# Two blocks of state-space scans between an embedding gate and a lattice of experts: fed steps, opening, last stage and gate products rearranged

## The chip, the cores and the metric

One NeuronCore of one Trainium2 chip. The time is that of one execution on the device, in microseconds. Its engines, as the profile names them: PE (TensorE, matrix products), DVE (VectorE), ACT (ScalarE), POOL (GpSimd) and SP (SyncE, which only issues DMAs here). Each runs its own list of instructions in order; they wait for one another by semaphores that count up.

## What is computed

Two sequences of 1024 tokens, 64 features each, all float32. Cut to what matters:

```python
vec, g = embedding[ids], gates[ids]                      # a gather of 2048 rows
frac = g * 1e9 - floor(g * 1e9)
h = vec * ((arange(64) < g) + frac / 1e9 * tanh(g))
xl = layernorm(layernorm(h))
x1, x2 = xl @ w1.T + b1, xl @ w2.T + b2                  # viewed as (8, 128, 64)
xc = conv1d(x1, width 3)
xf, xb = mamba(xc), flip(mamba(flip(xc)))                # two layers each
    # a layer: xi, z = rms(x) @ W; xi = silu(conv4(xi)); delta = softplus(..); B, C = ..
    # h_t = exp(delta A) h_{t-1} + delta xi B;  y = sum(h C) + D xi;  x += (y silu(z)) @ outw.T
h = h + (layernorm([xf, xb] @ down.T) * x2) @ w3.T + b3 + xl_in
xn = layernorm(h)
scores = softmax(top6(xn @ gate_w.T))                    # of 64 experts
h = h + layernorm(xn + sum_k scores_k (xn @ lattice_k) @ out_w.T + out_b)
```

## The kernel before

**Units and steps.** The two layers of the two directions are four blocks; a block has two batches. A (block, batch) pair is a *unit* `(i, b)`, eight in all, and each has 16 *steps*: a step scans 128 lanes (8 channels times 16 states) over 1024 times. `run_slots` (L186) writes the order for every engine: for each slot `s`, `slot(cur, prev, nxt, s)` does the step's own work, `prepare` makes the inputs of the next unit (its `xi`, `dl`, `uu`, B, C), `normalise` its norm, `second` (at slots in `SECOND_AT`) what the second batch of the first block still needs, `settle` and `close` the work behind the layers. Blocks 1 to 3 run in a loop of the device (`Fori`), the first nine slots and the last block are written out.

**A step.** SP spreads a group of `dl` from HBM over the partitions (L573). ACT makes the decay `exp(dl A)` (L1004). PE spreads `uu` from `stack` into PSUM `u_pair` (L1732), VectorE multiplies it by B (L1347) and scans (L1365). POOL multiplies the states by C (L689). PE sums them over states, four steps at a time (`sum_states`, L1708). A *fed* step takes another way: SP spreads `uu` from HBM into the state buffer `hst` (L563), POOL multiplies by B (L694), ACT writes the decay into PSUM, and VectorE only scans (L1361). `FED` (L80) says which steps: 3 and 11 of a unit, only 11 in the first unit, 3, 7, 11 and 15 in the last. The fed load is issued three slots ahead, POOL's product two. All waits count: `hc_summed` says how many steps are summed and so which of the eight state buffers are free.

**POOL's and SP's share of preparing.** POOL adds `dl` (L507, `prepare` slot 6), makes `uu` (L511, slot 7), `lo` (L516, slot 10) and the norm (L484). SP stores `dl` (slot 7) and `uu`, and moves `hi` (slot 10) and `lo` (slot 11) into `stack`. `d_mat`, the diagonal of D, is made by VectorE at step 2 of each block (L1334).

**Opening.** SP issues all loads in a row, POOL 16 gathers of 128 rows in four groups `q`. For each group VectorE makes the mask and `h` (`mask_start`, `mask_rest`), centres (`centre`), sums squares, and scales (`scale`); ACT makes squares, tanh and the inverse roots (`scale_of`, `scale_of_hn`). PE turns the groups, makes x1, x2 and the convolution. ACT's `norm_root` (L799) gives `r_ready`; VectorE then makes `xn_pk` in two halves (L1282). ACT loads the SiLU table (L850), makes `xi`, loads the exp/log table, and makes `abs`, exp and log of the step sizes. `direct` (L1549) spreads dl and uu of the first steps out of SBUF without the way over `stack`. Six filler products (`DUMMIES`) stand ahead of the turns. POOL's six additions to `h` and `hn` (L667) stand behind the gathers.

**Last stage.** Behind the layers: `close(b, k)`, k = 1 to 17, is the down projection, its norm, w3, the second norm, the gate's logits, the six largest and the softmax (k 11, 12), their turn (13), high and low parts (14), and the tokens (15 to 17). For b=0 it lies beside the last unit's steps (`CLOSE_AT`), for b=1 between the 64 *lattice products* `m` (`CLOSE_DVE`, `CLOSE_PE`). A lattice product is a feature times a score, made by VectorE (five in eight, L1481) or POOL (three in eight, L723) into a ring of six, which PE multiplies by the lattice (`use_product`, L1903). `spread_scores(r)` and ACT's `keep_scores(r)` give the scores of eight products. `end(b, k)` is the output projection, last norm and sum.

## Time and profile before

| | |
|---|---|
| median of 3 runs | 631.49 us (629.78 to 634.05) |
| the profiled execution | 630.71 us, its span 628.9 us |
| busy, share of the span | DVE 548.8 us (87%), POOL 487.3 (77%), PE 442.1 (70%), ACT 326.5 (52%) |
| granted TensorE clock | 0.865 of full speed, mean |
| DMA | 107.95 MB, 172 GB/s in the mean |

The span goes from the first to the last instruction. Busy time of an engine does not say what bounds a stage: the table of windows and the waits do. "Idle before, releaser" is how long the engine had stood and what ended it.

### The profile page before, as it was taken

What the parts mean: (1) busy time and instruction counts of PE and PEld (TensorE: products, weight loads), DVE (VectorE), ACT (ScalarE), POOL (GpSimd) and SP (SyncE); (2) the same over time, 40 slices, a digit from 0 to 9 for tenths busy, and PEclk for the clock granted to TensorE, in tenths of its full rate; (3) what the DMA queues carried; (4) which work ended last, traced back from release to release, by engine and by line L of the source; (5) the groups of instructions that cost most, each with busy time, mean ns of one, the idle gap of its engine ahead of it and who ended that gap; (6) DMA issues with size and microseconds to landing.
All of it is one profiled execution on the core that took longest, in us unless ns stands there. A gap on an engine that the chain in (4) does not pass through costs nothing.

```text
span 628.9 us, 6285 instructions
## 1 busy us (share of the span) xinstructions
PE 442.1 (70%) x1780; PEld 172.3 (27%) x1780; DVE 548.8 (87%) x503; ACT 326.5 (52%) x446; POOL 487.3 (77%) x232
## 2 busy tenths in 40 slices
PE   4488856866658668665865856875698347879975
PEld 2245311221222123121322312221253113223422
DVE  5567986999999989999998999999989998598592
ACT  1468785575476548547654864677546311321201
POOL 5432749979987998998799889979979857447762
PEclk9689998788798788999777798877889856989989
DMA  7704959977986996899499879958988894083000
GB/s 120 80 1 123 238 145 261 215 171 203 244 188 169 267 242 173 221 221 222 133 267 226 197 200 227 231 138 227 244 207 221 200 208 112 0 206 79 1 18 18
DMA packets 34470, 107.95 MB, mean 172 GB/s; under 512 B 6416, under 2 KB 8464, under 8 KB 34320
## 3 DMA queue, kind: packets, MB, share of 16 engines
q1 hardware_dynamic: 33936, 107.16, 69.7%
q0 software_dynamic: 512, 0.53, 2.2%
q8 instruction: 10, 0.16, 0.1%
q14 instruction: 12, 0.10, 0.1%
HBM read 89.85 MB, written 9.44 MB: 158 GB/s over the span
## 4 chain that ended last, share of the span: by engine, by line
issue 25%; DVE 20%; PE 20%; POOL 19%; DMA 8%; ACT 4%; SPq 2%; DVEq 1%; POOLq 0%; ACTq 0%
POOL arena L689 13%; PE u L1903 7%; DVE u L1347 6%; DVE arena L1365 6%; DMA arena<-dl_hbm 4%; DMA uu_hbm<-arena 2%; PE y L1708 2%; POOL arena L662 2%; DMA arena<-in_table,idx_u 1%; POOL arena L694 1%; POOL arena L507 1%; PE low_bank L1649 1%; PE u L1732 1%; DVE arena L1361 1%; POOL lo L516 1%
## 5 line engine op out<-in xcount | busy, mean ns | idle before, releaser
L689 POOL TENSOR_TENSOR arena<-arena 128x1024 f32<-128x1024 f32 x128 | 301.3, 2367 | 48.5 <-DVE arena L1365 37.7
L1365 DVE TENSOR_TENSOR_SCAN arena<-arena,u 128x1024 f32<-128x1024 f32 x111 | 253.8, 2287 | 17.9 <-ACT arena L1004 6.4
L1004 ACT ACTIVATE arena<-arena,a_cur 128x1024 f32<-128x1024 f32 x109 | 124.7, 1147 | 102.6 <-DMA arena<-dl_hbm 102.2
L1732 PE MATMUL u<-stack,sel 128*128 128x512 f32 x214 | 99.1, 549 | 111.6 <-DVE arena L1365 104.0
L1347 DVE TENSOR_TENSOR u<-u,arena 128x1024 f32<-128x1024 f32 x111 | 134.2, 1209 | 3.7 <-PE u L1554 2.0
L1732 PEld LDWEIGHTS u<-stack,sel 128*128 128x128 f32 x214 | 39.5, 219 | 192.2 <-DVE arena L1365 153.0
L1708 PE MATMUL y<-arena,cst 128*32 128x512 f32 x512 | 80.7, 733 | 14.2 <-POOL arena L689 14.1
L1903 PE MATMUL u<-arena 128*64 128x512 f32 x256 | 62.5, 632 | 3.6 <-DVE arena L1481 3.5
L723 POOL TENSOR_TENSOR arena<-arena 128x1024 f32<-128x1024 f32 x12 | 28.4, 2376 | 19.3 <-PE u L1903 19.3
L1361 DVE TENSOR_TENSOR_SCAN arena<-u,arena 128x1024 f32<-128x1024 f32 x17 | 38.6, 2273 | 4.5 <-POOL arena L694 4.5
L694 POOL TENSOR_TENSOR arena<-arena 128x1024 f32<-128x1024 f32 x17 | 40.2, 2366 | 0.0
L723 POOL TENSOR_TENSOR arena<-arena,hn 128x1024 f32<-128x1024 f32 x12 | 28.8, 2417 | 14.2 <-PE u L1903 9.2
L1527 PE MATMUL p_bank<-arena 64*128 64x512 f32 x56 | 31.9, 694 | 6.9 <-ACT arena L777 6.9
L1481 DVE TENSOR_TENSOR arena<-arena,y 128x1024 f32<-128x1024 f32 x20 | 23.6, 1216 | 10.0 <-PE u L1903 6.1
L1527 PE MATMUL low_bank<-arena 64*128 64x512 f32 x56 | 31.9, 694 | 0.0
L1004 ACT ACTIVATE u<-arena,a_cur 128x1024 f32<-128x1024 f32 x17 | 19.0, 1117 | 24.7 <-DVE arena L1365 18.3
L516 POOL TENSOR_TENSOR lo<-arena,hi 128x1024 fp32r<-128x1024 f32 x8 | 18.9, 2366 | 12.2 <-ACT hi L879 12.2
L1903 PEld LDWEIGHTS u<-arena 128*64 128x64 f32 x256 | 17.6, 142 | 39.4 <-issue 30.0
L1708 PEld LDWEIGHTS y<-arena,cst 128*32 128x32 f32 x512 | 13.5, 126 | 53.5 <-issue 29.2
L1481 DVE TENSOR_TENSOR arena<-arena,u 128x1024 f32<-128x1024 f32 x20 | 23.5, 1213 | 4.2 <-ACT hn L1095 1.7
L507 POOL TENSOR_TENSOR arena<-arena 128x1024 f32<-128x1024 f32 x7 | 16.6, 2366 | 7.0 <-ACT arena L965 7.0
L662 POOL DMA_INDIRECT arena<-in_table,idx_u x16 | 15.3, 957 | 8.1 <-issue 4.6
(379 smaller groups left out, 697.9 us busy)
## 6 DMA issues: line engine op xcount, KB each, us to landing
arena<-dl_hbm SPq DMA_DIRECT2D x126, 512.0 KB, 5.6
arena<-uu_hbm SPq DMA_DIRECT2D x17, 512.0 KB, 6.6
arena<-x_hbm SPq DMA_DIRECT2D x16, 512.0 KB, 11.3
dl_hbm<-arena SPq DMA_DIRECT2D x8, 512.0 KB, 4.5
stack<-hi SPq DMA_DIRECT2D x16, 256.0 KB, 7.0
stack<-lo SPq DMA_DIRECT2D x16, 256.0 KB, 6.2
uu_hbm<-arena SPq DMA_DIRECT2D x8, 512.0 KB, 6.0
wraw<-in_wpack SPq DMA_DIRECT2D x4, 385.5 KB
```

Of the source, the lines that this page charges most:

```text
L689: nc.gpsimd.tensor_tensor(hst[t % H_RING], hst[t % H_RING], crep[unit[1]], ALU.mult).then_inc(hc_done, 1)
L694: nc.gpsimd.tensor_tensor(hst[(s + 2) % H_RING], hst[(s + 2) % H_RING], brep[cur[1]], ALU.mult) \
L723: nc.gpsimd.tensor_tensor(zring[m % ZRING], x, scores, ALU.mult).then_inc(z_pool, 1)
L1004: nc.scalar.activation(decay, dta[t % A_RING], ACT.Exp, scale=a_cur[:, g:g + 1]).then_inc(dta_ready, 1)
L1347: nc.vector.tensor_tensor(u_pair[s % 2][:, :], u_pair[s % 2][:, :], brep[b], ALU.mult) \
L1361: nc.vector.tensor_tensor_scan(hst[s % H_RING], u_pair[s % 2][:, :], hst[s % H_RING], 0.0, ALU.mult, ALU.add).then_inc(scan_done, 1)
L1365: nc.vector.tensor_tensor_scan(hst[s % H_RING], dta[s % A_RING], u_pair[s % 2][:, :], 0.0, ALU.mult, ALU.add).then_inc(scan_done, 1)
L1481: nc.vector.tensor_tensor(zring[m % ZRING], x, scores[:, :], ALU.mult).then_inc(z_dve, 1)
L1527: last.append(nc.tensor.matmul(banks[half][:, cols], w_xi[r_, at:at + DI], xn_pk[r_, tap + cols.start:tap + cols.stop], start=(tap == 0), ...
L1708: last = nc.tensor.matmul(y_bank[half][32 * q:32 * q + 32, :], cst[:, SUM + m * 32:SUM + (m + 1) * 32], hst[t % H_RING][:, half * H:(half ...
L1732: last = nc.tensor.matmul(u_pair[t % 2][:, half * H:(half + 1) * H], sel[:, SEL + g * P:SEL + (g + 1) * P], stack[b][:, o:o + H], start=Tr ...
L1903: last = nc.tensor.matmul(lat_bank[b][half * D:(half + 1) * D, :], lat[:, n * D:(n + 1) * D], zring[m % ZRING][:, half * H:(half + 1) * H] ...
```

## The change

What it does, by place:

- **Fed steps.** `FED` is (3, 7); the first unit has none; the last keeps its four. For every fed step but 3, load and POOL product are one slot earlier. The counters (`fed_no`, `fed_turn`, `driven_no`) follow. `uu` is stored at slot 9, `lo` moved at slot 12; the first unit's store of `uu` is gone.
- **Opening.** SP waits for gather group 1 before `blk` and `both`, for group 3 before `outw_last`, `sel`, `reside` and the rest of `wraw`. VectorE does `set_blocks` behind group 0, `scale(1)` ahead of `mask_start(2)`, and `centre(3)`, the squares and their sum behind `xn`. POOL's additions also wait for `xn_ready`. ACT copies `sel` in `second(1)` and `x2` behind `square(2)`; `turn_x` moves from slot 4 to 8. PE has two more filler products, `direct` reads the raw `sel`, and its products run step by step. `relu(1)` stands ahead of `step_sizes(0)`, and ACT's second `abs` waits for it.
- **`d_mat`** is made by ACT (`diagonal`) a unit ahead.
- **Last stage.** Other places for `close` (b=1) and `end`; `end(0, 5)` behind all products; in `close(1, 1)` forward and backward products ahead of the wait for `yz`, and `spread_scores(1)` ahead of the last product; ACT keeps scores 1, 3 and 6 earlier.
- **Gate products (k 12).** The mask, its product with the exponentials and their sums are kept in the free half of the logits' PSUM banks.
- **Tokens and outputs** (k 17, `end` 5): one fused multiply-add for each tile of 64 columns in place of a scaling and an addition over wider operands.

```diff
-SECOND_AT, PREP_AT = {0: (0,), 1: (1,), 2: (2,), 3: (3,), 4: (4,)}, {
+SECOND_AT, PREP_AT = {0: (0,), 1: (1,), 2: (2,), 3: (3,), 4: (4,), 8: (5,)}, {
-FED, FED_LAST = (3, 11), (3, 7, 11, 15)
+FED, FED_LAST = (3, 7), (3, 7, 11, 15)
...
-        CLOSE_DVE = {6: (YZ,), 9: (2,), 11: (5,), 15: (9,), 16: (11, 12), 20: (14,), 28: (17,)}
-        CLOSE_PE = {1: (YZ,), 3: (1,), 4: (3,), 7: (7,), 10: (10,), 16: (13,), 22: (15,)}
-        END_DVE, END_PE = {48: (4,), 50: (5,)}, {40: (0,), 42: (2,)}
+        CLOSE_DVE = {4: (YZ,), 9: (2,), 11: (5,), 15: (9,), 16: (11,), 19: (12,), 24: (14,), 30: (17,)}
+        CLOSE_PE = {0: (YZ,), 3: (1,), 4: (3,), 7: (7,), 10: (10,), 20: (13,), 25: (15,)}
+        END_DVE, END_PE = {48: (4,)}, {40: (0,), 42: (2,)}
...
             sp.wait_ge(blk_zero, 1)
+            sp.wait_ge(gathered[1], 16 * TC)
...
+            sp.wait_ge(gathered[GROUPS - 1], 16 * TC)
             sp.dma_start(outw_last[:, :], outw[(BLOCKS - 1) * P:BLOCKS * P, :]).then_inc(last_in, 16)
...
+                for f in (3, 4):
+                    if cur is not None and s + f in fed_steps(cur) and f == (3 if s + f == FED[0] else 4):
+                        n, g = step_no(cur, s + f), group_of(s + f)
+                        sp.wait_ge(hc_summed, n + 1 - H_RING)
...
             pool.wait_ge(row_in, 16)
+            pool.wait_ge(xn_ready, 1)
...
+            def diagonal(col_of_d, n):
+                nc.scalar.copy(d_col[:, :], reside[:, col_of_d]).then_inc(a_fetched, 1)
+                act.wait_ge(a_fetched, n)
+                nc.scalar.activation(d_mat[:, :], cst[:, IDN:IDN + P], ACT.Copy, scale=d_col[:, :]).then_inc(d_made, 1)
...
             sum_squares(2)
-            centre(3)
             scale(2)
-            dve.wait_ge(front[3], F_CEN)
-            nc.vector.tensor_tensor(part(o_b[1], 3), part(o_a[1], 3), part(o_a[1], 3), ALU.mult).then_inc(squared, 1)
-            sum_squares(3)
...
+            centre(3)
+            square(3)
+            sum_squares(3)
             scale(3)
...
-                    nc.vector.tensor_tensor(c_e[b], c_rest[b], c_e[b], ALU.mult).then_inc(gate_step, 1)
-                    dve.wait_ge(gate_step, g0 + 7)
-                    nc.vector.tensor_reduce(stat_of(b, 9), tiles(c_e[b]), AX_X, ALU.add).then_inc(gate_step, 1)
+                    for half, src in enumerate(prep_bank):
+                        dve.wait_ge(gate_step, g0 + 5 + half)
+                        nc.vector.tensor_tensor(src[:, TC * D:2 * TC * D], src[:, TC * D:2 * TC * D],
+                                                two_halves(c_e[b])[half], ALU.mult).then_inc(gate_step, 1)
...
+                    for half, src in enumerate(prep_bank):
+                        for c in range(TC):
+                            j = half * TC + c
+                            cols = slice((b * J + j) * D, (b * J + j + 1) * D)
+                            last = nc.vector.scalar_tensor_tensor(h[:, cols], src[:, c * D:(c + 1) * D],
+                                                                  stat_of(b, 2)[:, j:j + 1], h[:, cols], ALU.mult, ALU.add)
...
+            end(0, 5)
             end(1, 4)
             end(1, 5)
...
+            pe.wait_ge(front[1], F_MASK)
+            for _ in range(2):
+                nc.tensor.matmul(p_bank[:, :], ident, row[:, 0:H], start=True, stop=True)
...
-            pe.wait_ge(dt_abs, 2)
-            pe.wait_ge(first_relu, 2)
             for k, (dt, done) in enumerate(((first_dt, first_u), (dt_made, u_made))):
...
                 pe.wait_ge(done, 1)
-                for half in range(2):
-                    for t in range(2):
-                        last = direct(t, uu, bank[2 * t:2 * t + 2], k, (half,))[0]
+                pe.wait_ge(dt_abs, 2)
+                pe.wait_ge(first_relu, 2)
+                for t in range(2):
+                    last = direct(t, uu, bank[2 * t:2 * t + 2], k)[1]
...
-                    pe.wait_ge(yz_done, 2 * BLOCKS - 1 + b)
                     pe.wait_ge(set_step, SET_BLK)
                     nc.tensor.matmul(p_bank[:, :], fwd_blk[:, :], xs[:, x_at(0, b):x_at(0, b) + H], start=True, stop=False)
                     nc.tensor.matmul(p_bank[:, :], bwd_blk[:, :], x_turned[:, b * H:(b + 1) * H], start=False, stop=False)
+                    pe.wait_ge(yz_done, 2 * BLOCKS - 1 + b)
+                    if b:
+                        spread_scores(1)
```

## Rows read from the trace of the kernel before

**Rows 1.** Busy time by stage (windows: start:end, length, busy time and count by engine, granted clock, DMA share, GB/s).
```profile
0.00:57.35 57.35, 35.94 (x155) 23.12 (x156) 34.65 (x114) 28.14 (x57) 23.05 (x26) 0.88 0.43 65
...
130.80:478.00 347.20, 243.03 (x894) 89.34 (x896) 332.81 (x196) 210.98 (x257) 311.34 (x140) 0.85 0.86 211
...
523.50:629.00 105.50, 88.41 (x454) 33.37 (x452) 74.09 (x102) 18.44 (x43) 59.71 (x26) 0.92 0.23 54
```

**Rows 2.** Waits of VectorE, 100 to 523 us (waited for: us in total, times, longest).
```profile
DVE arena L1361 <- POOL arena L694: 4.5, 1, 4.5
DVE arena L1365 <- ACT arena L1004: 3.6, 4, 1.2
DVE u L1347 <- PE u L1732: 1.5, 3, 1.1
```

**Rows 3.** Timeline of VectorE, opening (start, us, instruction, idle before and its releaser).
```profile
21.78 0.17 DVE L1126 TENSOR_SCALAR small<-arena 128x4 f32<-128x4 f32 x1 [3.41 <-DMA arena<-in_table,idx_u]
...
39.57 1.49 DVE L1273 TENSOR_TENSOR arena<-arena 128x256 f32<-128x256 f32 x1
...
41.79 0.88 DVE L1282 SCALAR_TENSOR_TENSOR arena<-u,both,arena 128x256 f32<-128x256 f32 x2
...
57.35 2.29 DVE L1365 TENSOR_TENSOR_SCAN arena<-arena,u 128x1024 f32<-128x1024 f32 x1
```

**Rows 4.** Issue to landing: the 16 gathers, and (DMA view, opening) the slowest `blk` loads.
```profile
DMA to landing us min/median/max: 5.6/7.1/9.0
...
blk<-in_mpack SPq DMA_DIRECT2D x2, 16.0 KB, 6.1
```

**Rows 5.** Windows around the rise of TensorE's granted clock in the opening.
```profile
26.00:32.00 6.00, 4.86 (x18) 3.57 (x17) 3.92 (x15) 3.16 (x9) 1.43 (x2) 0.50 0.26 12
...
35.60:41.00 5.40, 4.21 (x15) 1.72 (x13) 4.12 (x10) 3.76 (x10) 1.32 (x1) 1.00 0.00 0
```

**Rows 6.** Timeline of ACT in the opening: end of the norm root, SiLU table, first `abs`.
```profile
40.25 0.63 ACT L804 ACTIVATE arena<-arena 128x512 f32<-128x512 f32 x1
...
42.53 1.28 ACT L850 ACT_TABLE_LOAD   x1
...
48.26 0.69 ACT L860 ACTIVATE arena<-u,bias 128x512 f32<-128x512 f32 x1
```

**Rows 7.** Groups of VectorE instructions by line and shape, whole run (count, busy us, mean ns).
```profile
L1347 DVE TENSOR_TENSOR u<-u,arena 128x1024 f32<-128x1024 f32 x111 | 134.2, 1209 | 3.7 <-PE u L1554 2.0 <-PE u L1732 1.5
...
L1334 DVE TENSOR_SCALAR d_mat<-cst,reside 128x128 f32<-128x128 f32 x4 | 4.9, 1222 | 0.0
```

**Rows 8.** Timeline of ACT in the first unit: the cast of `hi` for the second.
```profile
98.14 1.05 ACT L970 CAST hi<-arena 128x1024 fp32r<-128x1024 f32 x1 [4.19 <-POOL arena L511]
```

**Rows 9.** Timeline of POOL around the dl addition of a middle unit.
```profile
197.68 2.38 POOL L689 TENSOR_TENSOR arena<-arena 128x1024 f32<-128x1024 f32 x1 [1.12 <-DVE arena L1365]
200.02 2.36 POOL L507 TENSOR_TENSOR arena<-arena 128x1024 f32<-128x1024 f32 x1
```

**Rows 10.** Timeline of VectorE, last unit and last stage.
```profile
498.69 0.60 DVE L1394 MAX8 top<-p_bank 128x8 f32<-128x64 f32 x4
...
538.54 1.22 DVE L1481 TENSOR_TENSOR arena<-arena,y 128x1024 f32<-128x1024 f32 x1 [3.83 <-ACT arena L1095]
...
555.04 2.07 DVE L1415 TENSOR_TENSOR arena<-arena 128x512 f32<-128x512 f32 x1
...
558.10 1.75 DVE L1421 TENSOR_TENSOR lo<-arena,small 128x512 f32<-128x512 f32 x1
...
601.74 2.56 DVE L1457 TENSOR_TENSOR hi<-hi,small 128x256 f32<-128x256 f32 x1
```

**Rows 11.** Timeline of TensorE, last stage (each product of a group is four matmuls).
```profile
559.91 0.63 PE L1509 MATMUL p_bank<-cst,lo 128*64 128x128 f32 x4 [3.60 <-DVE lo L1421]
...
575.00 7.09 PE L1903 MATMUL u<-arena 128*64 128x512 f32 x32
...
605.95 7.67 PE L1903 MATMUL u<-arena 128*64 128x512 f32 x28 [3.54 <-DVE arena L1481]
```

More of the change, by code:

```diff
@@ L109, in fed_steps @@
     if isinstance(unit[0], int) and unit == (0, 0):
-        return FED[1:]
+        return ()
     return FED_LAST if isinstance(unit[0], int) and unit == (BLOCKS - 1, 1) else FED
-def fed_place(unit, s):
-    steps = fed_steps(unit)
-    return steps.index(s) + len(FED) - len(steps[:2])
 def fed_no(unit, s):
-    return 4 * unit[0] + (2 * unit[1] + fed_place(unit, s))
+    return 4 * unit[0] + (2 * unit[1] - 1 + fed_steps(unit).index(s))
 def fed_turn(unit, s):
-    k = fed_place(unit, s)
-    return k % 2, 2 * unit[0] + (unit[1] + k // 2 + k % 2)
+    k = fed_steps(unit).index(s)
+    return k % 2, 2 * unit[0] + (unit[1] + k // 2)
 def driven_no(unit, s):
-    before = sum(k <= s for k in fed_steps(unit))
-    first = isinstance(unit[0], int) and unit == (0, 0)
-    return 2 * (STEPS - 2) * unit[0] + ((STEPS - 2) * unit[1] + s + (1 if first else 2) - before)
+    done = s + 1 - sum(k <= s for k in fed_steps(unit))
+    if isinstance(unit[0], int) and unit == (0, 0):
+        return done
+    return 2 * (STEPS - 2) * unit[0] + ((STEPS - 2) * unit[1] + 2 + done)
 def first_no(i, b):
@@ L509, in pool_share @@
                 eng.wait_ge(dt_made, w + 1)
-                eng.wait_ge(uu_stored, 16 * w)
+                if not (isinstance(w, int) and w == 1):
+                    eng.wait_ge(uu_stored, 16 * (w - 1))
                 ops.tensor_tensor(uu, dl, xi[b], ALU.mult).then_inc(u_made, 1)
@@ L689, in slot @@
                 nc.gpsimd.tensor_tensor(hst[t % H_RING], hst[t % H_RING], crep[unit[1]], ALU.mult).then_inc(hc_done, 1)
-                if cur is not None and s + 2 in fed_steps(cur):
-                    k, turn = fed_turn(cur, s + 2)
-                    pool.wait_ge(uu_spread[k], 16 * turn)
-                    nc.gpsimd.tensor_tensor(hst[(s + 2) % H_RING], hst[(s + 2) % H_RING], brep[cur[1]], ALU.mult) \
-                        .then_inc(fed, 1)
+                for f in (2, 3):
+                    if cur is not None and s + f in fed_steps(cur) and f == (2 if s + f == FED[0] else 3):
+                        k, turn = fed_turn(cur, s + f)
+                        pool.wait_ge(uu_spread[k], 16 * turn)
+                        nc.gpsimd.tensor_tensor(hst[(s + f) % H_RING], hst[(s + f) % H_RING], brep[cur[1]], ALU.mult) \
+                            .then_inc(fed, 1)
             def normalise(unit, s):
@@ L893, in second @@
                 if k == 1:
+                    act.wait_ge(sel_in, 16)
+                    nc.scalar.copy(sel[:, :], sel_raw).then_inc(sel_done, 1)
                     act.wait_ge(conv_made, 2)
@@ L1252, in _, with square @@
             set_up()
+            def square(q):
+                dve.wait_ge(front[q], F_CEN)
+                nc.vector.tensor_tensor(part(o_b[q // 2], q), part(o_a[q // 2], q), part(o_a[q // 2], q), ALU.mult) \
+                    .then_inc(squared, 1)
             mask_start(0)
@@ L1257, in _ @@
             sum_squares(0)
+            set_blocks()
             mask_start(1)
@@ L1316, in _ @@
             relu(0)
+            relu(1)
             step_sizes(0)
-            relu(1)
             inputs(0)
@@ L1423, in close @@
+                    for half, src in enumerate(prep_bank):
+                        nc.vector.tensor_tensor(tiles(two_halves(c_gw[b])[half]), tiles(src[:, TC * D:2 * TC * D]),
+                                                stat_of(b, 10)[:, half * TC:(half + 1) * TC].unsqueeze(2)
+                                                .to_broadcast([P, TC, D]), ALU.mult).then_inc(gate_step, 1)
                 if k == 14:
@@ L1547, in convolve, with direct @@
                 last.then_inc(conv_made, 1)
-            def direct(t, src, dst, k, halves=(0, 1)):
+            def direct(t, src, dst, k):
                 side, g = divmod(group_of(t), NG // 2)
```

132 lines of the change are left out of this document (61 added, 71 removed).

## The prediction

> **What bounds the kernel now.** I read the table by stage first [rows 1]. Between 130.8 and 478 us VectorE is busy 332.8 of 347.2 us: the scan steps run one behind another, and nothing but VectorE work itself can shorten them. In the opening (0 to 57.35 us, where the first scan starts) it is busy 34.7 of 57.4: a chain over all engines. After the last scan (523.5 us on) TensorE leads with 88.4 of 105.5. So an edit is worth its VectorE time in the middle, and at the two ends what it takes from a chain. The waits of VectorE in the scan stage [rows 2] are few: 4.5 us once for POOL's fed product, 3.6 for ACT's decays, 1.5 for TensorE.
>
> The sum is made against the profiled execution, 630.7 us with a span of 628.9. The median of the runs shown, 631.5, is 0.8 above it.
>
> **Opening.** VectorE starts on gather group 1 at 21.78 after 3.41 idle [rows 3]. Its last gather was issued at 12.92; the shortest issue to landing is 5.6 and the longest 9.0 [rows 4], and the weight loads (`blk`, `sel`, `reside`) are queued beside them. The change holds these loads back until groups 1 and 3 have landed, so I take the short landing: 18.4. That is also when VectorE is through with group 0, which has `set_blocks` behind it. 3.4 us less. The price: the eight `blk` and `both` issues (about 0.65 each) now start at 18, and with a landing of 4.4 to 6.1 [rows 4] they end at 27 to 29, later than the 25.8 at which the features would be ready. So x1 starts at about 27 instead of 30.71.
>
> TensorE's granted clock is 0.50 from 26 to 32 us, the 1.2 GHz level, after a pause, and 1.00 from 35.6 on [rows 5]. Two filler products straight behind the first six, and turns that come 3.4 us sooner, leave hardly a pause, so I take the high level for x1, x2 and the convolution: 4.9 us from the start of x1 to its end instead of 6.9. ACT now does two `keep_x2` copies (1.45) behind the tanh, which waits for gather group 3 (last issue 22.92, landing at about 28.3). The squared convolution starts at 32.0 instead of 37.6, and `r_ready` comes at 35.3 instead of 40.88 [rows 6]: 5.6 less.
>
> Then comes what speaks against the change. `centre(3)`, `square(3)` and `sum_squares(3)` now follow `xn`, but ACT's `scale_of(3)` and `scale_of_hn(1)` still stand ahead of its SiLU table load. Before, that load began 1.65 us after `r_ready` [rows 6]. Now: VectorE's two halves of `xn` (to +1.2), 0.41+0.17+0.42 for `centre(3)`, 0.42, 0.42, and 1.0 for ACT: load at +4.2. Moreover POOL's six additions to `h` and `hn` now wait for `xn_ready` and begin in the same moment; a VectorE operation with all its operands in SBUF took 1.49 instead of 0.42 beside one [rows 3]. If three of them wait, the load begins at +7. The second SiLU waited 1.0 us for TensorE before, so ACT reaches the first `abs` 0.8 to 3.5 us later counted from `r_ready` (before: 48.26, 7.4 behind it). I take 3.1, because POOL's three b=0 operations have nothing to wait for but `xn_ready`. `abs` at 35.3+7.4+3.1 = 45.8, 2.5 sooner.
>
> From there to the first scan: `direct` no longer waits for the second `abs` before the dl products, and both halves of step 0 come before step 1 (of 3.8 us of products in a row, the last 0.6 are no longer waited for); about 1.2 less, with 0.2 for ACT waiting on `relu(1)` counted. Opening together 3.7 less; bounds: nothing (gathers land as before) and 6.5 (no contention).
>
> **First unit.** Step 11 is no longer fed: its product of 1.21 us is back [rows 7], the wait of 4.5 [rows 2] goes. It does not go whole: ACT casts `hi` at 98.14 only after 4.19 us of waiting for POOL [rows 8], and the decay of step 11 is behind it, ready at 100.8; the scan began at 102.83. 2.1 less. Against it `turn_x` (four copies of 0.62) now stands ahead of step 10's decay: 0.6 more. Net 1.5; bounds 3.3 and -1.
>
> **Middle units.** `d_mat` leaves VectorE: four operations, 4.9 us busy [rows 7], of which the next product began 1.34 later each in the loop and 0.56 in the first unit, 4.5 in all. They were 1.42 instead of 0.2 to 0.3 because POOL was at work; on ACT a 128x128 scaling took 0.40 and hides in its idle time (60 waits for dl loads). The other fed step moves from 11 to 7. VectorE's work stays the same. POOL has it ahead of the dl addition instead of behind: it waited 1.12 us before step 5's product and then added dl at 200.02 [rows 9]; two such gaps hold the 2.37, so dl comes on time and everything behind it (`lo`, `xn`) comes 2.4 sooner. The 3.6 us of late decays stood where POOL and SP were behind (steps 13, 14); with `lo` sooner and its move one slot later SP waits less. I take 3.0 of 3.6+0.4; bounds 0 and 4.0. SP's fed load at slot 3 waits for the sums of the unit before, which were there at about 182 when slot 3 began at 182.9; ACT's wait for scan 5 holds it 1.3 us, with 3.5 until it is needed: nothing on the path.
>
> **b=0 gate chain, beside the last unit.** `L1415` with one operand in PSUM is two of 0.42 instead of 2.30; `L1417` and `L1421` 0.16 longer each. VectorE is the bound there: 1.4 less.
>
> **Last stage.** (1) The last state sums come one product sooner, forward and backward products are made ahead of the wait for `yz`, `spread_scores(1)` and its copies come first: step 8's product, which VectorE began at 538.54 after 3.83 idle [rows 10], can begin at 536.1. (2) For b=1, `L1415` 2.07 and `L1421` 1.75 beside POOL [rows 10] become two of 0.42 each: 2.2 less. TensorE waited 3.60 for `L1421` and then ran its next products at 1.8 instead of 0.89 [rows 11]. With `close(1, 12)` three products later it still waits 2 to 3 us, at product 19. Worked through, product 19 starts at 558.8 where product 16 started at 561.04: 2.2+3x0.89, less 1.1 for the turn that now comes behind it, 3.8; for the slow restart that may stay I take 3.0. (3) `end(0, 5)` leaves the product loop. VectorE spent 598.8 to 604.7 on it, of which `L1457` 2.56 [rows 10]; TensorE waited 3.54 and then took 7.67 for seven products [rows 11], against 0.89 each at the high clock, 6.2. 3.5+1.4 = 4.9 less, because nothing else is late: POOL needs 7.1 per eight products, VectorE 5.8, TensorE 7.1 plus 0.7 for the scores. (4) At the very end `L1457` and `L1463` (1.76) become eight of 128x64.
>
> For such small operations the trace has four MAX8 of 128x64 in 0.60 [rows 10]; two such groups, 1.2, so 0.5 less at the end and 0.8 and 0.3 in `close(b, 17)`, which the waits cover.
>
> The Trainium skill (VectorE: DVE Perf Modes, the section on the TRN2 errata) says against this that many small tiles pay the fixed latency per tile, (N+151)/0.96 ns: eight of 64 columns are 1.8 us by that estimate, 0.1 more than before, not 0.5 less; the MAX8 row does not bear that out.
>
> Last stage 3.0+4.9+0.5 = 8.4; bounds 3 and 12.
>
> **Sum.** 3.7+1.5+4.5+3.0+1.4+8.4 = 22.5; 630.7-22.5 = 608.2, at the median's height **609**. With the bounds of the terms not all on one side, 601 to 616.
>
> **Rivals.** *A: the opening gives nothing.* Gathers land as late as now, or the late `blk` and the late table load take all back. For it: the load behind `sum_squares(3)` is certain. 613. *B: the last stage stays.* TensorE is bound by another wait (POOL needs 7.1 of every 7.8 us, or VectorE at product 19), only 2 of the 8.4 come: 615; with A and without the 3.0 us of decays 622, with the gate terms short as well up to 628. *C: slower.* Fed step 7 is late: SP stands at slot 3 for the sums of 16 steps, the dl loads stand behind it, and VectorE waits in each of the seven units that have a fed step 7 what it waited once for a fed product, 4.5. 31.5-22.5 makes 9 more, 640; from 3.2 us per unit on it decides. Against it: the sums were there 1 us ahead, and the load (6.6 to landing) has until 193. *D: the opening's edits don't do what they say* (the fillers don't hold the clock, ACT is the bound all along): 2 of its 3.7 us are lost, 611, inside the forecast's own range.
>
> **Chances.** Forecast 0.57, A 0.14, B alone 0.13, A and B together 0.10, C 0.06. The range 601 to 621 takes in A and B and leaves out the last two and a little below. 1% of this kernel, 6.3 us, is what a measurement can tell: faster 0.85, within 0.09, slower 0.06.
>
> **What would show it.** Right: VectorE's first gather wait ends near 18.4, first scan near 53.6; clock 1.00 from 20 to 41; the SiLU load 5 to 7 us behind `r_ready`; no `d_mat` on VectorE; no wait for L694; decays never late in the loop; TensorE without a gap from product 20 to the end. Wrong: `blk` landing after 30; a wait of SP before the fed load; VectorE waiting for `fed`; a gap of over 4 us before product 19; small operations of 0.2 us each.

## The result, and the profile after

The changed kernel takes 612.35 us (median of 4 runs, 610.84 to 614.0) against 631.86 us for the kernel before on the same chip: ratio 0.9691, 95% interval 0.9649 to 0.9733. Forecast were 609 us and a range of 601 to 621, with faster as the likeliest sign. The profiled execution took 612.03 us, its span is 610.2; before it was 628.9. All medians and ratios here are of executions in the chip's usual state; one execution of d1 below (620.33 us) was in its slower state and is left out.

The table by stage shows the change where it was forecast, but not in the forecast shares. Cut at the first scan, at the scan of step 3 of unit (0, 1), and at the last scan, the lengths are:

```
                          before   changed   difference   forecast
to the first scan          57.35     59.04        +1.7        -3.7
first unit                 74.59     73.12        -1.5        -2.0
middle (to last scan)     389.27    381.19        -8.1        -8.4
last scan to the end      107.69     96.85       -10.8        -8.4
```

Of the prediction's 4.5 for `d_mat`, about 0.5 belongs to its operation in the first unit and is counted there. Of the kernel before there is one trace only, so how far its stages move from one execution to the next is not known; for the changed code the traces below show it.

The windows of the changed kernel (start:end, length, then busy time and count of each engine, TensorE's granted clock, DMA share, GB/s), to be held against [rows 1]:

```profile
0.00:59.04 59.04, 39.16 (x158) 24.49 (x158) 34.62 (x113) 26.60 (x55) 22.96 (x26) 0.91 0.45 64
130.00:460.00 330.00, 237.53 (x831) 83.24 (x832) 319.42 (x187) 208.28 (x257) 302.81 (x136) 0.83 0.91 215
515.60:610.20 94.60, 85.02 (x452) 33.10 (x450) 69.72 (x124) 18.47 (x43) 59.11 (x26) 0.93 0.27 64
```

In the last stage TensorE is now busy 85.0 of 94.6 us: its busy time fell by 3.4, and its idle time from 17.1 to 9.6. In the opening VectorE is as busy as before (34.6 us against 34.7) in a longer stretch, so there the time went into waits.

VectorE's timeline behind the norm root of the changed kernel (start, us, instruction, idle before and its releaser) answers to [rows 3]:

```profile
38.47 0.21 DVE L1292 SCALAR_TENSOR_TENSOR arena<-u,both,arena 64x3 f32<-64x3 f32 x1 [1.78 <-ACT arena L802]
38.71 0.88 DVE L1295 SCALAR_TENSOR_TENSOR arena<-u,both,arena 128x256 f32<-128x256 f32 x2
39.51 0.41 DVE L1173 TENSOR_REDUCE small<-h 128x4 f32<-128x256 f32 x1
39.95 1.07 DVE L1175 TENSOR_SCALAR small<-small 128x4 f32<-128x4 f32 x1
41.05 1.22 DVE L1177 TENSOR_TENSOR arena<-h,small 128x256 f32<-128x256 f32 x1
42.31 1.37 DVE L1267 TENSOR_TENSOR arena<-arena 128x256 f32<-128x256 f32 x1
43.71 0.42 DVE L1181 TENSOR_REDUCE small<-arena 128x4 f32<-128x256 f32 x1
```

ACT in the same stretch; `r_ready` comes at the end of L802, 38.37 (before 40.88, [rows 6]):

```profile
37.74 0.63 ACT L802 ACTIVATE arena<-arena 128x512 f32<-128x512 f32 x1
44.17 0.30 ACT L735 ACTIVATE small<-small,eps 128x4 f32<-128x4 f32 x1 [5.80 <-DVE small L1181]
...
45.15 1.28 ACT L852 ACT_TABLE_LOAD   x1
...
49.36 0.69 ACT L864 ACTIVATE arena<-u,bias 128x512 f32<-128x512 f32 x1 [0.35 <-PE u L1603]
```

And TensorE. It waited for `blk`, ran x1 and x2 slowly, and was slow again in the step products (L1603, 1.99 before) after ACT's idle time had stopped it twice:

```profile
24.27 1.09 PE L1534 MATMUL u<-cst,arena 128*64 128x128 f32 x8 [0.44 <-DVE arena L1185]
28.82 1.71 PE L1553 MATMUL u<-arena,blk 128*128 128x512 f32 x2 [3.46 <-DMA blk<-in_mpack]
30.33 1.92 PE L1556 MATMUL u<-arena,blk 128*128 128x512 f32 x2
...
45.22 1.09 PE L1534 MATMUL low_bank<-cst,arena 128*64 128x128 f32 x8 [2.14 <-DVE arena L1185]
47.28 3.75 PE L1603 MATMUL u<-arena,w_dt 128*128 128x256 f32 x8 [0.97 <-ACT arena L856]
```

Its granted clock in these stretches (same columns as the windows above): 0.50 is the 1.2 GHz level.

```profile
28.80:30.40 1.60, 1.57 (x3) 0.70 (x4) 0.80 (x6) 0.00 (x0) 0.00 (x0) 0.63 0.41 86
30.40:32.20 1.80, 1.80 (x4) 0.72 (x3) 0.00 (x0) 1.46 (x5) 0.00 (x0) 0.50 0.86 345
45.20:46.40 1.20, 1.09 (x8) 0.85 (x8) 1.20 (x3) 1.20 (x1) 1.11 (x2) 0.96 0.00 0
47.20:51.00 3.80, 3.72 (x9) 3.04 (x10) 1.42 (x2) 3.37 (x5) 0.39 (x1) 0.50 0.00 0
```

In the last stage, TensorE around product 19, where [rows 11] had a wait of 3.60 and slow products behind it, and VectorE's last work:

```profile
549.18 1.08 PE L1929 MATMUL u<-arena 128*64 128x512 f32 x4
551.24 1.08 PE L1929 MATMUL u<-arena 128*64 128x512 f32 x4 [0.98 <-DVE arena L1499]
552.25 0.63 PE L1528 MATMUL p_bank<-cst,lo 128*64 128x128 f32 x4
```

```profile
595.08 3.98 DVE L1479 SCALAR_TENSOR_TENSOR lo<-hi,small,h 128x64 f32<-128x64 f32 x8
604.31 0.76 DVE L1466 TENSOR_TENSOR arena<-u,row 128x256 f32<-128x256 f32 x2 [5.26 <-ACT arena L1085]
...
606.10 1.66 DVE L1479 SCALAR_TENSOR_TENSOR lo<-arena,small,h 128x64 f32<-128x64 f32 x8 [0.38 <-ACT small L1094]
```

Behind product 19 TensorE has no gap any more; `end(0, 5)` (595.08) lies beside it and holds nobody.

### The profile page after: what moved, and what is told of

Same layout as the page of the kernel before. It is cut to its first block, busy times and chain, and to the rows that moved or that the text cites. A ratio compares the mean times of both kernels' runs of the same rounds, so it can differ in the third digit from the quotient of the medians.

```text
span 610.2 us, 6316 instructions
## 1 busy us (share of the span) xinstructions
PE 448.4 (73%) x1786; PEld 173.1 (28%) x1786; DVE 539.0 (88%) x524; ACT 328.4 (54%) x454; POOL 484.3 (79%) x231
## 4 chain that ended last, share of the span: by engine, by line
DVE 27%; issue 27%; PE 23%; POOL 10%; DMA 5%; ACT 5%; DVEq 1%; SPq 1%; POOLq 0%; ACTq 0%
DVE u L1359 13%; PE u L1929 8%; DVE arena L1377 6%; POOL arena L686 6%; DVE arena L1373 3%; DMA stack<-lo 2%; PE y L1730 2%; DMA arena<-dl_hbm 1%; PE p_bank L1546 1%; POOL arena L507 1%; POOL arena L658 1%; PE u L1756 1%; ACT arena L1013 1%; DMA arena<-in_table,idx_u 1%; POOL arena L502 1%
## 5 line engine op out<-in xcount | busy, mean ns | idle before, releaser
L1013 ACT ACTIVATE arena<-arena,a_cur 128x1024 f32<-128x1024 f32 x110 | 125.8, 1147 | 102.4 <-DMA arena<-dl_hbm 102.1
L1756 PE MATMUL u<-stack,sel 128*128 128x512 f32 x216 | 103.7, 567 | 98.4 <-DVE arena L1377 83.0
L1756 PEld LDWEIGHTS u<-stack,sel 128*128 128x128 f32 x216 | 41.1, 225 | 187.2 <-DVE arena L1377 136.6
L1929 PE MATMUL u<-arena 128*64 128x512 f32 x256 | 59.3, 607 | 1.0 <-DVE arena L1499 1.0
L1373 DVE TENSOR_TENSOR_SCAN arena<-u,arena 128x1024 f32<-128x1024 f32 x16 | 36.4, 2273 | 0.0
L1730 PEld LDWEIGHTS y<-arena,cst 128*32 128x32 f32 x512 | 12.1, 119 | 47.2 <-issue 28.7
L1671 PE MATMUL p_bank<-arena,wraw 128*128 128x512 f32 x28 | 16.5, 673 | 10.2 <-ACT arena L991 10.1
```

What stands on the lines that cost most here:

```text
L1013: nc.scalar.activation(decay, dta[t % A_RING], ACT.Exp, scale=a_cur[:, g:g + 1]).then_inc(dta_ready, 1)
L1373: nc.vector.tensor_tensor_scan(hst[s % H_RING], u_pair[s % 2][:, :], hst[s % H_RING], 0.0, ALU.mult, ALU.add).then_inc(scan_done, 1)
L1730: last = nc.tensor.matmul(y_bank[half][32 * q:32 * q + 32, :], cst[:, SUM + m * 32:SUM + (m + 1) * 32], hst[t % H_RING][:, half * H:(half ...
L1756: last = nc.tensor.matmul(u_pair[t % 2][:, half * H:(half + 1) * H], sel[:, SEL + g * P:SEL + (g + 1) * P], stack[b][:, o:o + H], start=Tr ...
L1929: last = nc.tensor.matmul(lat_bank[b][half * D:(half + 1) * D, :], lat[:, n * D:(n + 1) * D], zring[m % ZRING][:, half * H:(half + 1) * H] ...
```

## The experiments

The theory: the opening's loss comes from the order behind `xn` (centre(3) to sum_squares(3) behind it, POOL's additions beside them, ACT's SiLU load behind both), and the rest of the gain from where the prediction put it. The rivals: the late `blk` loads and the clock ahead of `r_ready`; a middle bound by DMA. Each kernel is the changed one with one edit, unless said; its ratio is to the kernel before, run beside it. The changed kernel itself has 0.9691 (0.9649 to 0.9733) above and 0.9734 (0.9702 to 0.9767) when it was run again (a0), so a difference of 2 or 3 us in the whole time settles little, and the edits to the opening are read by stage. The code is cut; `...` marks what is left out.

**e1_adds_free**, POOL's additions not held:

```diff
-            pool.wait_ge(xn_ready, 1)
```

> The changed kernel, but POOL's six additions to h and hn no longer wait for xn_ready. Theory (the opening lost its gain behind xn, where the SiLU table load stands 6.8 us behind r_ready): in the changed kernel centre(3)'s tensor_scalar, its addition and square(3) took 1.07, 1.22 and 1.37 us beside POOL's b=0 additions; with these gone from there, the first two fall to 0.17 and 0.42, the square may stay beside the b=1 addition. SiLU load 1.7 us sooner (43.4), first scan near 57.2, about 610.6 us at the median's height. Rival (what was lost was lost ahead of r_ready, by the late blk loads): the additions now run beside the masks of groups 2 and 3, r_ready stays at 38.4 or gets later, first scan within 0.5 of 59.04.

609.75 us, ratio 0.9689 (0.9668 to 0.9710). In this execution `r_ready` came at 40.40, later than in the seven executions that have the changed kernel's opening (37.96 to 39.94), so the rival was right in part. POOL's first addition, 1.27 us from 24.80 on, now ran beside the scaling of gather group 1, which took 2.23 us instead of 0.42 and held TensorE's second turn for 2.25:

```profile
24.14 2.23 DVE L1184 TENSOR_TENSOR arena<-arena,small 128x256 f32<-128x256 f32 x1 [0.60 <-ACT small L737]
26.43 1.97 PE L1533 MATMUL u<-cst,arena 128*64 128x128 f32 x8 [2.25 <-DVE arena L1184]
```

x1 then waited for `blk` all the same (29.48) and ran with the convolution 7.6 us, against 6.3 in the changed kernel's trace; how much of the later `r_ready` is the edit's is not shown. Behind `r_ready` all three operations fell to their short times, and the load came 4.1 behind `r_ready`, not 6.8:

```profile
41.98 0.17 DVE L1174 TENSOR_SCALAR small<-small 128x4 f32<-128x4 f32 x1
42.18 0.42 DVE L1176 TENSOR_TENSOR arena<-h,small 128x256 f32<-128x256 f32 x1
42.64 0.43 DVE L1266 TENSOR_TENSOR arena<-arena 128x256 f32<-128x256 f32 x1
```

So POOL's additions cost 2.6 of the 6.8 us behind `r_ready`. From `r_ready` to the first scan it took 16.8 us instead of 20.7, 3.9 less: TensorE paused less, stayed at the high level, and its step products took 1.97 us and not 3.75. The first scan came at 57.19:

```profile
45.03 1.09 PE L1533 MATMUL low_bank<-cst,arena 128*64 128x128 f32 x8
46.66 1.97 PE L1602 MATMUL u<-arena,w_dt 128*128 128x256 f32 x8 [0.55 <-ACT arena L855]
```

**e2_centre_first**, the three steps ahead of `xn`:

```diff
             sum_squares(2)
+            centre(3)
+            square(3)
+            sum_squares(3)
             scale(2)
...
-            centre(3)
-            square(3)
-            sum_squares(3)
             scale(3)
```

> The changed kernel, but centre(3), square(3) and sum_squares(3) stand between sum_squares(2) and scale(2), ahead of xn; POOL's wait for xn_ready stays. Theory (order behind xn): VectorE has 1.85 and 1.78 us idle there, so they cost nothing; the SiLU load begins at 39.5 to 40 instead of 45.15, TensorE has no pause before the step products, which take 2.0 instead of 3.75 us at granted clock 1.00, abs(0) at about 45.3 instead of 49.36, first scan at 54 to 55, so 607 to 608 us at the median's height. Rival (the opening is bound ahead of r_ready, and TensorE or the relu chain takes up the slack behind it): the load is early but the first scan comes less than 1.5 us sooner, 611 us or more.

608.62 us, 0.9662 (0.9642 to 0.9683). ACT in this kernel, `r_ready` at 40.49:

```profile
39.86 0.63 ACT L802 ACTIVATE arena<-arena 128x512 f32<-128x512 f32 x1
40.39 0.28 ACT L735 ACTIVATE small<-small,eps 128x4 f32<-128x4 f32 x1
...
41.36 1.28 ACT L852 ACT_TABLE_LOAD   x1
```

The load is 0.9 behind `r_ready`, and the first scan 15.6 instead of 20.7: the order behind `xn` is worth 5.1 us. The scan stood at 56.1 and not at 54 to 55 because `r_ready` itself came 2.1 later in this execution, behind a `blk` that landed at 30.28. The trace of d1, which has the same opening, bears this out: `r_ready` at 38.39, the load 0.9 and the first scan 15.6 behind it, at 53.99.

**e3_no_hold**, the `both` and `blk` loads not held for gather group 1:

```diff
-            sp.wait_ge(gathered[1], 16 * TC)
```

> The changed kernel, but the loads of both and blk no longer wait for gather group 1; those of outw_last, sel, reside and wraw still wait for group 3. Theory that the hold is too long (TensorE waited 3.46 us for blk and ran x1, x2 and most of the convolution at granted clock 0.50 to 0.63 behind it): x1 starts at 26.3 instead of 28.82, when the features are there, at clock 1.00; r_ready at about 35 instead of 38.37, but the tanh of group 3 (gathered at 28.6) then ends it at 36; first scan 2 to 3 us sooner, 609.5 to 610.5. Rival (the small blk loads are what delays the gathers): group 1 is gathered near 21.8 as in the kernel before instead of 19.0, x1 at 28.5 or later, first scan at 59 or later, 612 or more.

611.39 us, 0.9706 (0.9662 to 0.9750). Group 1 was there at 21.06 (21.78 before; 18.6 to 19.4 with the hold), so the small `blk` loads do delay the gathers, as the rival has it; x1 began at 29.50, bound by the features. With the hold, x1 began between 28.43 and 30.41 in eleven executions, bound by `blk`. The hold moves the wait from one transfer to another and gains nothing that can be measured.

**e4_fillers**, three more filler products ahead of x1:

```diff
+            for _ in range(3):
+                nc.tensor.matmul(p_bank[:, :], ident, row[:, 0:H], start=True, stop=True)
             pe.wait_ge(blk_in, 128)
             make_x1(0, bank[1])
```

> The changed kernel with three more filler products (about 3 us at the high clock) between the turn of group 1 and x1, where TensorE waited 3.46 us for blk. Theory that the pause cost the clock: granted clock 1.00 from 28.8 to 35, x1 to the end of the convolution in 4.9 instead of 6.3 us, r_ready 1.2 us sooner; the first scan 1.2 sooner if nothing else binds, 611.1 us. Rival (the clock there does not matter, since ACT's tanh of group 3 and keep_x2 stand in the way, or it stays low in spite of the products): r_ready less than 0.4 us sooner, first scan unchanged.

611.18 us, 0.9719 (0.9676 to 0.9763). `blk` landed late here (x1 at 30.41), so `r_ready` was no sooner (38.51), but what followed ran at the high level:

```profile
26.43 3.56 PE L1586 MATMUL p_bank<-row,cst 128*128 128x512 f32 x6
30.41 1.12 PE L1553 MATMUL u<-arena,blk 128*128 128x512 f32 x2 [0.43 <-DMA blk<-in_mpack]
31.38 1.02 PE L1556 MATMUL u<-arena,blk 128*128 128x512 f32 x2
```

From the start of x1 to the end of the convolution it took 4.8 us instead of 6.3 (6.2 to 7.5 in the seven executions with the changed kernel's opening). That is the 4.9 of the prediction, which the two fillers of the change did not bring about. The step products, too, ran at the high level (1.96 us, granted clock 1.00 from 47.4 to 51.0), although TensorE had stood the same 2.15 and 0.98 us ahead of them. The first scan came at 57.95, 19.4 behind `r_ready` instead of 20.7; the whole time shows no gain that can be told from the spread.

**u1_dmat_dve**, `d_mat` by VectorE again:

```diff
+                    if s == 2 and b == 0:
+                        dve.wait_ge(cst_in, 16)
+                        dve.wait_ge(res_in, 16)
+                        nc.vector.tensor_scalar(d_mat[:, :], cst[:, IDN:IDN + P],
+                                                reside[:, bass.ds(cur[0] * RES + NG, 1)], None, ALU.mult) \
+                            .then_inc(d_made, 1)
...
-                    diagonal(bass.ds(i * RES + NG, 1), 2 * i + 1)
```

> The changed kernel with d_mat made by VectorE again, at step 2 of each b=0 unit, and the two ACT operations for it gone. Theory (the prediction's term of 4.5 us): four operations of about 1.2 us beside POOL, each delaying the next product by 0.6 to 1.3, the middle is 4 to 4.5 us longer, 616.5 at the median's height of 612.3. Rival (in the first unit the scans of steps 10 to 14 wait for dl loads anyway, and what VectorE loses ahead of them is taken from those waits): the first d_mat costs nothing, 3 to 3.5 in all, 615.5.

616.98 us, 0.9818 (0.9789 to 0.9848). The middle took 383.6 us. In nine executions whose middle is that of the changed kernel it took 379.2 to 381.2, with 380.2 as their median: 3.4 us for the three `d_mat` operations in it, the prediction's 4.0 for these three nearly whole. This trace is of the fastest of the four executions (615.17); the other three, without a trace, took 0.9 to 3.6 us more, so 3.4 may be low.

**u3_end_in_loop**, `end(0, 5)` back at product 50:

```diff
-        END_DVE, END_PE = {48: (4,)}, {40: (0,), 42: (2,)}
+        END_DVE, END_PE = {48: (4,), 50: (5,)}, {40: (0,), 42: (2,)}
...
-            end(0, 5)
             end(1, 4)
```

> The changed kernel with end(0, 5), now eight small operations, back in the product loop at product 50. Theory (the prediction's 4.9 us): VectorE is held 4 us beside POOL, TensorE waits 3 to 3.5 for its product and then runs some products at the lower clock level, 4 to 5 us more, less 0.3 us that the tail no longer needs, 616.5. Rival (the gain came from elsewhere in the last stage, since the eight operations now hold the port less): under 1.5 us more, 613.5 or less.

617.82 us, 0.9815 (0.9788 to 0.9842). TensorE, and VectorE's part of it:

```profile
588.05 1.08 PE L1928 MATMUL u<-arena 128*64 128x512 f32 x4
592.62 9.04 PE L1928 MATMUL u<-arena 128*64 128x512 f32 x28 [3.48 <-DVE arena L1499]
```

```profile
585.89 5.54 DVE L1479 SCALAR_TENSOR_TENSOR lo<-hi,small,h 128x64 f32<-128x64 f32 x6
```

A wait of 3.48 and then seven products in 9.04 us instead of 6.2: [rows 11] over again. The end took 102.1 us, against 95.3 to 96.9 in eleven executions of kernels that keep `end(0, 5)` and the gate products as changed: 5.2 to 6.8 us. Beside POOL, six of the small operations took 5.54 us, 0.9 each, where they take 0.2 alone.

**u4_gate_sbuf**, `close(b, 12)` on SBUF operands:

```diff
-                        nc.vector.tensor_tensor(src[:, TC * D:2 * TC * D], two_halves(c_rest[b])[half], src[:, 0:TC * D],
-                                                ALU.not_equal).then_inc(gate_step, 1)
+                        rest = two_halves(c_rest[b])[half]
+                        nc.vector.tensor_tensor(rest, rest, src[:, 0:TC * D], ALU.not_equal).then_inc(gate_step, 1)
...
+                    nc.vector.tensor_tensor(c_e[b], c_rest[b], c_e[b], ALU.mult).then_inc(gate_step, 1)
```

> The changed kernel with the products of close(b, 12) on SBUF operands again, all other edits of the last stage kept. Theory (prediction): b=0 costs 1.4 on VectorE, 1.4 to 1.7 on the path; b=1 costs 2.2 to 2.5, half of it hidden, because product 19 waited only 0.98 us, so 1.5 to 2.5 on the path, and TensorE waits 3 us ahead of product 19 with a slow restart of up to 1.5: 3.5 to 5 us more in all, 616 to 617. Rival (close(b, 12) three products later has made room, and the order does it alone): b=1 costs nothing, 1.5 in all, 613.8.

620.43 us (616.81 to 623.07), 0.9878 (0.9847 to 0.9909). The profiled execution is the fastest of the four; in it b=0 adds 1.3 to the middle (381.5), as forecast, and b=1 makes the end 101.2, 4.2 to 5.9 more. The product takes 2.51 us instead of twice 0.43, VectorE begins the lattice products behind the chain at 553.40 instead of 549.98, and TensorE waits for them:

```profile
548.22 2.51 DVE L1427 TENSOR_TENSOR arena<-arena 128x512 f32<-128x512 f32 x1
```

```profile
554.67 1.33 PE L1923 MATMUL u<-arena 128*64 128x512 f32 x4 [3.92 <-DVE arena L1493]
```

The rival falls. Why the other three executions were 3.5 to 6.3 us longer than this one is open; they have no trace.

**d1_extra_load**, e2_centre_first with a load that nobody reads, at slot 10 of each first batch (and one more at slot 2 of the first unit):

```diff
+                if s == 10 and cur is not None and cur[1] == 0:
+                    sp.wait_ge(spare_in, 16 * cur[0] + 16)
+                    sp.dma_start(spare[:, :], wpack[bass.ds(cur[0] * P, P), 0:992]).then_inc(spare_in, 16)
```

> The kernel of e2_centre_first with one more load of 508 KB, read by nobody, at slot 10 of each b=0 unit (and one early at slot 2 of the first unit). Its first scan came 3.0 us sooner than in the changed kernel, but step 13's scan at 132.5 as before; the DMA engines were busy 1.00 and more of the time from 105 to 125 us and the dl loads took 9.8 us instead of 5.4. Theory (the rest of the first unit is bound by DMA throughput): 508 KB at 220 GB/s are 2.3 us, step 13's scan at about 134.5, and 2 to 3 us more at the end, 610.5 to 611.5 against 608.6 for e2; where the share is 0.86 to 0.92, in later units, little. Rival (the decays wait for the issue of their load by SP or for scans, and throughput has room): less than 0.7 more at both places.

611.97 us (610.64, 611.97 and 615.84), 0.9719 (0.9688 to 0.9750). The trace is of the slowest of the three. In it the first unit took 78.7 us against 76.4 in e2, the theory's 2.3 more, but no more than this unit moves between executions of one code (a0 below). The middle took 385.8 against 379.6: 6.2 for three loads, where the theory said little. The two stages together are 8.5 us, while the ratios of d1 and e2 differ by only 3.6: the trace overstates the usual cost of these loads, and how it falls on the stages in the faster executions is not shown. VectorE's waits in the middle (133 to 520 us) were 8.1 us here and 3.2 in e2, in this order:

```profile
DVE arena L1392 <- ACT arena L1059: 3.3, 1, 3.3
DVE arena L1384 <- ACT arena L1020: 2.4, 3, 2.0
DVE arena L1373 <- PE y L1737: 1.9, 1, 1.9
DVE u L1366 <- PE u L1763: 0.5, 1, 0.5
```

```profile
DVE arena L1366 <- PE y L1730: 1.7, 1, 1.7
DVE h L1455 <- ACT small L1076: 1.2, 1, 1.2
DVE arena L1385 <- ACT arena L1052: 0.3, 1, 0.3
```

This raised a second rival for the middle, DMA as its bound, which f1 tests.

**f1_one_fed**, step 3 the only fed step of the six units between the first and the last (with its counting adapted):

```diff
-FED, FED_LAST = (3, 7), (3, 7, 11, 15)
+FED, FED_LAST = (3,), (3, 7, 11, 15)
```

> The changed kernel with step 3 as the only fed step of the six units between the first and the last; step 7 gets its product on VectorE and no load of uu_hbm. Theory 1 (the middle is bound by VectorE, as the prediction has it, and an extra load hurts only in bursts): six products of 1.21 us more, 7.3 us, less 1 us of waits, 618. Theory 2 (after the changes the middle is bound by DMA throughput, since three extra loads of 508 KB in its later blocks cost 6 us in d1): six loads of 512 KB fewer give back 2 us each against 1.2 us of VectorE, 607 to 610, and waits of VectorE fall.

620.13 us, 0.9855 (0.9832 to 0.9877), 8.3 us above the changed kernel in the same comparison. The middle took 387.7, 7.5 more than 380.2: six products of 1.21 are 7.3. The DMA share fell and VectorE stayed as full as it was; the window from 311 to 400 us, here and in the changed kernel:

```profile
311.00:400.00 89.00, 62.56 (x220) 20.63 (x222) 86.52 (x52) 52.75 (x69) 79.53 (x37) 0.85 0.86 209
```

```profile
311.00:400.00 89.00, 63.09 (x220) 20.66 (x216) 85.78 (x51) 54.09 (x70) 81.50 (x39) 0.85 0.96 226
```

The middle is bound by VectorE; DMA as its bound falls. A load less gives nothing here; that the load added at slot 10 cost because it stood ahead of loads that were due is likely but not shown.

**u5_wide_adds**, tokens and outputs by wide operations (the two hunks of the change in `close(b, 17)` and `end(b, 5)` undone):

```diff
+                        nc.vector.tensor_tensor(tiles(scaled), tiles(scaled),
+                                                stat_of(b, 2)[:, half * TC:(half + 1) * TC].unsqueeze(2)
+                                                .to_broadcast([P, TC, D]), ALU.mult).then_inc(end_step, 1)
...
+                        nc.vector.tensor_tensor(two_halves(c_gw[b])[half], scaled, two_halves(h[:, mine])[half], ALU.add) \
+                            .then_inc(out_ready, 1)
```

> The changed kernel with tokens and outputs scaled and added by wide operations again (close(b, 17) and end(b, 5)), all else kept. The prediction had the tile-by-tile form 0.5 us faster at the very end and free elsewhere: 612.8. By what the changed kernel's trace shows (eight of 128x64 in 1.66 us against 1.76 us for the four wide ones) the end is 0.1 us different: 612.4. Rival: in close(1, 17), in the product loop beside POOL, the wide form waits for the port and costs 1 to 2 us that TensorE feels, 613.5 to 614.

610.91 us, 0.9702 (0.9681 to 0.9722), against 611.87 and 0.9734 (0.9702 to 0.9767) for the changed kernel beside it: the tile-by-tile form gains nothing that can be measured.

**a0_changed_again**, no edit.

> The changed kernel again, on the chip of the three kernels beside it, so that they can be held against it: first scan at 59 to 60.5 (its x1 start has been 28.8 to 30.4 in the kernels with this opening), SiLU load 6.8 us behind r_ready, ratio 0.969 to the kernel before, both theories.

611.87 us, 0.9734 (0.9702 to 0.9767), first scan at 58.94. Stage by stage: first unit 74.98 (73.12 in the first trace of the same kernel), middle 380.15, end 95.43. Over eleven executions whose first unit is the changed kernel's, it took 73.0 to 76.4.

**b1_opening**, a version to beat both: e2's order, e4's fillers, and the `blk` loads held for gather group 0 only.

```diff
-            sp.wait_ge(gathered[1], 16 * TC)
+            sp.wait_ge(gathered[0], 16 * TC)
```

> The changed kernel with three edits to its opening: centre(3), square(3) and sum_squares(3) ahead of xn, three more filler products ahead of x1, and the loads of both and blk held only until gather group 0 is in. Theory (order behind xn, late blk, clock): x1 at about 27 at granted clock 1.00, r_ready at 36 to 37, SiLU load 0.9 behind it, first scan at 51.5 to 53, 7 us sooner than in the changed kernel; DMA throughput in the first unit takes back about half, so 3 to 4 us in all, 608.5 to 609.5 where the changed kernel has 612.3. Rival 1 (the gathers of group 1 suffer again from the blk loads, 21 to 22 instead of 19.2): x1 at 29.5, first scan at 54, 610. Rival 2 (the first unit takes back everything, its end is set by DMA alone): no gain, 612.

605.01 us, median of 6; ratio 0.9652 (0.9613 to 0.9691) to the kernel before, whose median was 629.18. It is 6.9 us below the changed kernel's median beside it, and the fastest of all; by the two intervals the difference is 1 to 10 us, and by the ratios 5.2. The trace is of the fastest execution; two of the six took 609.92 and 612.02. First scan at 53.39, first unit 73.2. Rival 2 falls: the first unit did not take the gain back (73.2 lies at the low end of its spread, so one trace can't say that it took nothing). So does rival 1: group 1 was there at 19.00, although the loads were issued from 12.01 on. x1 began at 29.80, not at 27: it had no wait for `blk`, whose last load was issued at 16.49, but the fillers had been slow themselves and x1 came straight behind them.

```profile
24.46 1.66 PE L1534 MATMUL u<-cst,arena 128*64 128x128 f32 x8 [0.45 <-DVE arena L1185]
26.05 3.91 PE L1586 MATMUL p_bank<-row,cst 128*128 128x512 f32 x6
29.80 1.02 PE L1553 MATMUL u<-arena,blk 128*128 128x512 f32 x2
```

The features were ready at 27.65, so two fillers fewer may give 2 us more, if the clock holds without them; that was not tried.

## Why the prediction was right, and where it was not

**Opening: this step failed.** The prediction took 3.7 us less, bounds 0 to 6.5; it was 1.7 more in the trace, 1.0 to 2.5 more over the seven executions with this opening, outside its bounds. The gathers did their part: group 1 was there at 19.02 (18.4 forecast, 21.78 before). The mechanism that "speaks against the change" was named and was right as well: the load was to begin 5 to 7 us behind `r_ready` and began 6.8 behind it, in each of nine executions of kernels that keep this order, and e1 and e2 show what makes it up, 2.6 for POOL's additions and 3.3 for the order.

Three of its terms were mis-sized. (1) x1 at 27 at the high level: `blk` came at 28.4 to 30.4 in the eleven executions, x1 ran at the lower clock behind the wait, and `r_ready` was 3.1 late by the prediction's count: 1.8 for `blk`, 1.4 for the clock, less 0.1 (e4 shows what the clock is worth, 1.5).

(2) The load was priced at the point where it begins, 3.1 us at `abs`; measured from `r_ready`, `abs` came 11.0 behind it and not 10.5.

(3) Between `abs` and the first scan 1.2 us less were forecast, and it took 0.6 more (9.68 instead of 9.09). Half of this is the clock: ACT's idle time had stopped TensorE, whose step products took 3.75 instead of 1.99 and whose next ones were slow too; in e1, e2, e4, d1 and b1, with step products of 1.96 to 1.99, the stretch took 8.78 (in a0 too, where only the step products were slow and not those behind them). Even that is 0.3 less and not 1.2. The reordering of `direct` did not save its 0.6: from TensorE's first product of it to VectorE's first operation on `u` it took 3.9 us, as before (53.78 to 57.70; 52.08 to 56.01).

A wait was costed; the lower clock behind it was not. Rival D said that the fillers might not hold the clock, which is what happened. Rival A named the late `blk` and the late load, but not a loss; its 613 is nearer to the measured 612.35 than the forecast's 609, and only the stages tell the two apart.

**First unit: not shown.** The trace has 1.5 less, for 1.5 and the 0.5 of `d_mat`; that they are so near is luck, since two executions of the same kernel differ by 1.9 here, and the kernel before (74.59) lies inside the spread of the changed code. What stands is the mechanism: no wait for POOL's fed product is left, and small ones for decays (four of 0.3 to 0.7) and for u products (1.0 and 0.8) have come in its place.

**Middle: right.** 8.1 in the trace and 9.1 against the ordinary 380.2, for 8.4. `d_mat` 3.4 in the loop (u1) for 4.0; the gate chain at b=0 1.3 (u4) for 1.4; decays late 1.1 us instead of 3.6 behind 130 us [rows 2], 2.5 for 3.0. In a0 no decay was late any more, but other waits came in their place (2.0 for ACT's L1052, 1.2 for its L1076); all of VectorE's waits in the middle were 5.7 before, 3.5 in the changed kernel's trace and 3.7 in a0, 2.0 to 2.2 less. So 1 to 2 us of the gain are not accounted for, and the move of the fed step from 11 to 7 was not tested by itself. Rival C fell: VectorE never waited for `fed`, and f1 shows what the two fed steps rest on, six products of 1.2 us that go to POOL.

**Last stage: right in its mechanisms, too small in size.** 10.8 for 8.4; 10.8 to 12.4 over the executions. `end(0, 5)` out of the loop was put at 4.9 and is 5.2 to 6.8 (u3). The gate chain was put at 3.0 for product 19, keeping a wait of 2 to 3 us there; only 0.98 was left and no slow restart, and u4 puts it at 4.2 to 5.9. Rival B fell: TensorE has no other wait that takes its place. What point (1) of the prediction gives, step 8's product made sooner, was not tested by itself. The bounds of 3 and 12 held in the trace (10.8).

**Small operations: the row was the wrong one.** They are 0.21 us each (1.66 for eight), not the 0.15 of the MAX8 row [rows 10], and u5 finds no gain for the 0.5 forecast. The Trainium skill (VectorE: DVE Perf Modes, TRN2 errata) charges every small tile the fixed latency, 1.8 us for eight as an estimate by its formula, which it gives for 512 and 2048 columns; the trace is much nearer to that than to my 1.2.

In the trace the sum was missed by 3.8 us (18.7 less instead of 22.5): 5.4 in the opening, 0.5 in the first unit and 0.3 in the middle, against 2.4 more than forecast in the last stage. That the total fell well inside the range owes something to luck: the last stage gave more than forecast where the opening, outside its own bounds, gave less. Of the prediction's own signs, the SiLU load, `d_mat` and the gapless end came as forecast; the first scan near 53.6 and the clock of 1.00 from 20 to 41 did not, and one of the signs of being wrong came, small operations of 0.2 us each.

## What to carry to other kernels

Where steps are moved behind a milestone, ask what other engine still has them ahead of its next work, and what else the same milestone releases: both can land on the same few operations. When a wait on TensorE goes or comes, add what its products cost at the lower clock behind it, in the same sum. Before trusting a term of 1 to 2 us, see how much that stage moves between two executions of one kernel.

## What the runs showed of the hardware

- A VectorE operation with SBUF operands of only 128x4 took 1.07 us beside POOL and 0.17 without it (e1), one of 128x256 1.22 and 0.42: its size hardly matters. Many small ones are hit most: 0.9 each in u3, against 0.21.
- After a pause of 3.46 us TensorE was granted 0.63 for x1 and 0.50 for x2; after two of 2.14 and 0.97 it fell from 0.96 to 0.50 again. The two pauses were followed by slow step products (3.42 to 3.75 us) in eight executions and not in the ninth, e4, where they were 2.15 and 0.98 and the clock stayed at 1.00: such pauses can take the clock down and need not, and what decides it is not shown. With fillers up to 0.43 us ahead of x1, x1 ran at the high level (e4), but fillers that come in a low stretch are slow themselves (b1: three in 3.91 us).
- The small loads of `blk` delay the gathers beside them: group 1 at 21.78 (before) and 21.06 us (e3) with them, 18.6 to 19.4 with the hold. Issued from 12.01 us on, behind group 0, they did not delay group 1 (b1, 19.00).
- Between executions whose code for the stage is the same, the first unit, 73 to 76 us, moved by 3.5 us, and the middle, 380 us, by 2.0.
